# Powers of e behind the first gathers, slots' weights two units later, and the last shared quarter's first product among the last expert's chunks

### What is the reference?

```python
xt = x.reshape(T, D)                                  # T = 1024, D = 256
probs_full = softmax(xt @ gate_w)
top_p, top_i = lax.top_k(probs_full, 2)
for k in range(2):
    e, w = top_i[:, k], top_p[:, k]
    pos = ...                                         # the token's place in its expert
    keep = pos < cap                                  # cap = 160
    buf = zeros((E, cap, D)).at[e, pos_c].set(xt * keep, mode='drop')
    h = gelu(einsum('ecd,edf->ecf', buf, w1) + b1)    # f = 1024
    y = einsum('ecf,efd->ecd', h, w2) + b2
    y = y + einsum('ecr,erd->ecd', gelu(einsum('ecd,edr->ecr', buf, wd)), wu)
    out = out + y[e, pos_c] * keep * w
sh = gelu(xt @ sw1 + sb1) @ sw2 + sb2 + gelu(xt @ swd) @ swu
out = out + 0.2 * sh                                  # x + tanh(g_ffn) * out
```

### What does the change do?

The powers of e on GpSimd stand behind the gathers of experts 0 and 1, and every gather from expert 3's on comes one expert earlier in GpSimd's order. `weights_of_tokens` goes from among unit 2's hidden parts to the stage of unit 3 (u = NQ0), `slot_weights` into unit 5's first product, and `weights_of_slots`, with the scaling of expert 0's rows, to the stage of unit 4. The weights' sums lie in another bank. At the end the last expert's chunk 0 comes straight behind unit 9's second product, then expert 6's transposes, and unit 11's first product is cut in three, the thirds around chunks 1 and 2; ScalarE's and VectorE's orders follow.

```diff
@@ -208,7 +208,7 @@
         LOGITS = MISC[:, 0:NT * 2 * E]
         COUNT = MISC[:, 128:128 + NT * TOPK * E]
         TABLE = MISC[:, 256:256 + 3 * NG]
-        WEIGHTS = MISC[:, 336:336 + 3 * NG]
+        WEIGHTS = ROWS_B[:, 256:256 + 3 * NG]
         COLUMNS = [bank[0:(B - 1) * TB * KD, 288:288 + P] for bank in (MISC, H_PS[2])]
         EVERYWHERE = [bank[:, 416:416 + NT * KD] for bank in (MISC, H_PS[2])]
 
@@ -599,10 +599,16 @@
                     split_w2(u + 1, 1)
                 if not by_rows(u):
                     expert_out(u, 1)
-                gelus(u + 2)
-
-            for c in range(2):
-                split_w2(UNITS - 1, c)
+                if u < UNITS - 3:
+                    gelus(u + 2)
+
+            last = UNITS - 1
+            gelus(last, range(0, 3))
+            w2_high(last, 0)
+            gelus(last, range(3, 6))
+            w2_high(last, 1)
+            wu_high(last)
+            gelus(last, range(6, FU))
             act.wait_ge(added[E - 1], 16 * CH)
             rest = S * (B - 1)
             act.dma_start(out_rows[0:rest, :], acc_rows[0:rest, :]).then_inc(stored, 16)
@@ -689,11 +695,6 @@
             for b in range(1, B):
                 inverse_std(b, mean_var2, rstd2, ln2_stats, ln2_rstd)
 
-            pool.wait_ge(ex_in_done, 2)
-            pool.wait_ge(consts, N_CONST)
-            pool.tensor_tensor(ex[:, :, :].rearrange("p i e -> p (i e)"), euler[:, :, :].rearrange("p i e -> p (i e)"),
-                               ex_in[:, :, :].rearrange("p i e -> p (i e)"), ALU.pow).then_inc(ex_done, 1)
-
             def gather(e):
 
                 if e >= 2:
@@ -722,10 +723,15 @@
             pool.wait_ge(tok_done, 1)
             gather(0)
             gather(1)
+            pool.wait_ge(ex_in_done, 2)
+            pool.wait_ge(consts, N_CONST)
+            pool.tensor_tensor(ex[:, :, :].rearrange("p i e -> p (i e)"), euler[:, :, :].rearrange("p i e -> p (i e)"),
+                               ex_in[:, :, :].rearrange("p i e -> p (i e)"), ALU.pow).then_inc(ex_done, 1)
             gather(2)
+            gather(3)
             for e in range(E):
-                if e + 3 < E:
-                    gather(e + 3)
+                if e + 4 < E:
+                    gather(e + 4)
                 add_rows(e)
 
 
@@ -888,32 +894,29 @@
                         last = pe.matmul(ACC[d][:, 0:EC], wu_st[0:LR, buf, part], hs[0:LR, par, :], start=False, stop=True)
                     last.then_inc(down_ps, 1)
 
-            def down_by_chunks(between):
+            def down_chunk(c):
 
 
                 u = LAST
                 s, buf, par = wset(u), w2_buf(u), u % 2
...
+                n = rows_of(c)
+                part = slice(c * P, c * P + n)
+                dst = (*ACC, ROWS_A)[c][0:n, 0:D]
+                if c < KD:
+                    pe.wait_ge(acc_free, KD * (u - 1) + c + 1)
+                else:
+                    pe.wait_ge(y_banks, CH * (E - 1))
+                for f in range(FT):
                     if c == 0:
-                        pe.wait_ge(h_split, PAIRS * (u + 1))
-                        pe.wait_ge(wu_lo_done, wu_adds(u))
-                    pe.matmul(dst, hs[:, par, part], wu_st[:, buf, :], start=False, stop=True).then_inc(down_ps, 1)
+                        pe.wait_ge(h_split, PAIRS * u + f // 2 + 1)
+                        if f % (FT // 2) == 0:
+                            pe.wait_ge(w2_lo_done, 2 * s + f // (FT // 2) + 1)
+                    products(dst, h_hi[par][:, f, part], h_lo[par][:, f, part], w2_hi[buf][:, f, :], w2_lo[buf][:, f, :],
+                             f == 0, False)
+                if c == 0:
+                    pe.wait_ge(h_split, PAIRS * (u + 1))
+                    pe.wait_ge(wu_lo_done, wu_adds(u))
+                pe.matmul(dst, hs[:, par, part], wu_st[:, buf, :], start=False, stop=True).then_inc(down_ps, 1)
 
             def dispatch(e, g):
 
@@ -921,8 +924,6 @@
                 if e == 0:
                     pe.wait_ge(x2t_done, B)
                 else:
-                    if e == 1:
-                        pe.wait_ge(slot_w_done, 2)
                     pe.wait_ge(xg_lo_done, len(DG) * e + g)
                 for c in cs:
                     n = rows_of(c)
@@ -939,8 +940,6 @@
                 pe.wait_ge(acc_free, KD * (u + 1))
                 if e:
                     pe.wait_ge(y_banks, CH * e)
-                else:
-                    pe.wait_ge(xg_lo_done, len(DG))
                 for bank, chunks in ((ROWS_A, (0, 1)), (ROWS_B, (2,))):
                     for c in chunks:
                         n = rows_of(c)
@@ -972,6 +971,7 @@
             def slot_weights():
 
                 pe.wait_ge(wt_done, 3)
+                pe.wait_ge(xg_lo_done, len(DG))
                 for c in range(NT * TOPK):
                     last = pe.matmul(WEIGHTS, lo_hot[:, c, :], hi_wt[:, c, :], start=c == 0, stop=c == NT * TOPK - 1)
                 last.then_inc(weights_ps, 1)
@@ -1033,15 +1033,24 @@
             down(1, 1, range(3, 6))
             dispatch(0, 1)
             down(1, 1, range(6, FU))
-            up(3, between={4: slot_weights})
-            for u in range(2, UNITS - 2):
+            up(3)
+            for u in range(2, UNITS - 3):
                 e = u + 2 - NQ0
                 if e < E:
                     dispatch(e, 0)
                 down(u, 0, between={FT - 1: lambda: dispatch(e, 1)} if e < E else {})
                 down(u, 1)
-                up(u + 2, between={} if is_shared(u) else {4: lambda: expert_rows(u)})
-            down_by_chunks({})
+                up(u + 2, between={} if is_shared(u) else
+                   {4: lambda: expert_rows(u), 6: slot_weights} if u == NQ0 else {4: lambda: expert_rows(u)})
+            for d in range(KD):
+                down(UNITS - 3, d)
+            down_chunk(0)
+            expert_rows(UNITS - 3)
+            up(UNITS - 1, range(0, 3))
+            down_chunk(1)
+            up(UNITS - 1, range(3, 6))
+            down_chunk(2)
+            up(UNITS - 1, range(6, FU))
             for d in range(KD):
                 down(UNITS - 1, d)
 
@@ -1278,15 +1287,15 @@
                     dve.tensor_scalar(y_sb[0:n, e % 2, c, :], bank[0:n, (c % 2) * D:(c % 2 + 1) * D], slot_w[0:n, col:col + 1],
                                       None, ALU.mult).then_inc(y_banks, 1)
 
-            def last_rows():
+            def last_rows(c):
 
                 e = E - 1
-                dve.wait_ge(added[e - 2], 16 * CH)
-                for c in range(CH):
-                    n, col = rows_of(c), e * CH + c
-                    dve.wait_ge(down_ps, KD * LAST + c + 1)
-                    dve.tensor_scalar(y_sb[0:n, e % 2, c, :], (*ACC, ROWS_A)[c][0:n, 0:D], slot_w[0:n, col:col + 1],
-                                      None, ALU.mult).then_inc(y_banks, 1)
+                if c == 0:
+                    dve.wait_ge(added[e - 2], 16 * CH)
+                n, col = rows_of(c), e * CH + c
+                dve.wait_ge(down_ps, KD * LAST + c + 1)
+                dve.tensor_scalar(y_sb[0:n, e % 2, c, :], (*ACC, ROWS_A)[c][0:n, 0:D], slot_w[0:n, col:col + 1],
+                                  None, ALU.mult).then_inc(y_banks, 1)
 
             tie = [P, NT, E]
             big = [P, NT * TOPK, NG]
@@ -1432,7 +1441,6 @@
             split_hidden(2, 0)
             split_hidden(2, 1)
             split_hidden(2, 2)
-            weights_of_tokens()
             split_hidden(2, 3)
             shared_out(1, [0])
             w1_low(3, 0)
@@ -1444,8 +1452,6 @@
             shared_out(1, [1])
             for p in range(PAIRS):
                 split_hidden(3, p)
-                if p == 2:
-                    weights_of_slots()
 
             for u in range(2, UNITS - 2):
                 e = u + 2 - NQ0
@@ -1455,24 +1461,38 @@
                     split_w1(u + 2)
                 if e < E:
                     dispatch_lo(e, 1)
+                if u == NQ0:
+                    weights_of_tokens()
                 if new_set(u + 1):
                     for c in range(2):
                         split_w2(u + 1, c)
                     split_wu(u + 1)
+                if u == NQ0 + 1:
+                    weights_of_slots()
+                    expert_rows(NQ0)
                 if is_shared(u):
                     shared_out(u)
-                for p in range(3):
+                if u == UNITS - 3:
+                    break
+                for p in range(PAIRS):
                     split_hidden(u + 2, p)
-                if not is_shared(u):
-                    expert_rows(u)
-                for p in range(3, PAIRS):
-                    split_hidden(u + 2, p)
-
-            for c in range(2):
-                split_w2(UNITS - 1, c)
-            split_wu(UNITS - 1)
-            last_rows()
-            shared_out(UNITS - 1)
+                    if p == 2 and u > NQ0:
+                        expert_rows(u)
+
+            last = UNITS - 1
```

(21 more changed lines are left out.)

### What did one profiled run look like?

The page is one execution under the profiler, slowest core; times in us unless marked ns, Lnnn a source line. Parts: engine busy times, 40 slices in busy tenths (PEclk is TensorE's granted clock), DMA queues, the critical chain, the costliest instruction groups (busy, mean ns, idle before and its releaser), DMA issues.

```text
span 243.9 us, 4331 instructions
## 1 busy us (share of the span) xinstructions
PE 217.3 (89%) x1600; PEld 209.1 (86%) x1600; DVE 184.6 (76%) x382; ACT 148.4 (61%) x299; POOL 106.3 (44%) x96
## 2 busy tenths in 40 slices
PE   0286899999998799999999999999999999999950
PEld 0175788899997799999999999999999999999950
DVE  2899997988989579877796895986967958939201
ACT  3596787882477366576594665865955946686000
POOL 4274411211997605000096284482681801806630
PEclk9996599999999999999999999999999999999995
DMA  6798011049312700942736648549349365362481
GB/s 224 248 211 210 3 44 43 26 163 309 110 48 75 291 10 24 259 164 70 274 46 178 231 56 269 143 54 356 59 97 330 44 165 192 43 185 23 45 192 65
DMA packets 26124, 34.02 MB, mean 139 GB/s; under 512 B 4492, under 2 KB 22856, under 8 KB 26056
## 3 DMA queue, kind: packets, MB, share of 16 engines
q1 hardware_dynamic: 21016, 26.67, 34.2%
q0 software_dynamic: 3968, 5.25, 13.1%
q10 hardware_dynamic: 1120, 1.84, 2.3%
HBM read 28.76 MB, written 6.55 MB: 145 GB/s over the span
## 4 chain that ended last, share of the span: by engine, by line
PE 54%; DVE 18%; DMA 11%; issue 5%; POOL 5%; ACT 3%; POOLq 1%; ACTq 1%; SPq 0%; DVEq 0%
PE ps L736 16%; PE ps L738 15%; PE ps L737 15%; POOL acc_rows L716 5%; DMA ctx_sb<-in_ctx_dram 3%; DMA xg<-x_rows,tok_idx 3%; DMA acc_rows<-y_sb,tok_idx 3%; DMA x_sb<-acc_rows 2%; PE ps L932 2%; PE ps L949 2%; DVE h_lo L1236 1%; DVE power L1119 1%; PE ps L888 1%; ACT gl L454 1%; PE ps L765 1%
## 5 line engine op out<-in xcount | busy, mean ns | idle before, releaser
L716 POOL DMA_INDIRECT acc_rows<-y_sb,tok_idx x24 | 45.3, 1888 | 70.5 <-DVE y_sb L1278 63.7
L454 ACT ACTIVATE gl<-ps,bias_t 128x320 f32<-128x320 f32 (+1 forms) x96 | 48.7, 511 | 42.5 <-PE ps L738 42.2
L1236 DVE TENSOR_TENSOR h_lo<-gl,h_hi 128x640 fp32r<-128x640 f32 (+1 forms) x48 | 37.2, 779 | 5.8 <-ACT h_hi L439 4.6
L736 PE MATMUL ps<-xgt_hi,w_hi 128*128 128x320 f32 x128 | 40.3, 315 | 1.2 <-DVE xgt_lo L1264 1.2
L737 PE MATMUL ps<-xgt_lo,w_hi 128*128 128x320 f32 x128 | 39.6, 309 | 0.0
L738 PE MATMUL ps<-xgt_hi,w_lo 128*128 128x320 f32 x128 | 39.6, 309 | 0.0
L703 POOL DMA_INDIRECT xg<-x_rows,tok_idx x24 | 29.8, 1240 | 16.3 <-PE ps L932 9.4
L1234 DVE CAST h_hi<-gl 128x640 fp32r<-128x640 f32 x32 | 15.7, 491 | 25.2 <-ACT gl L454 25.1
L736 PEld LDWEIGHTS ps<-xgt_hi,w_hi 128*128 128x128 f32 x128 | 24.1, 188 | 1.4 <-DVE xgt_lo L1264 1.4
L737 PEld LDWEIGHTS ps<-xgt_lo,w_hi 128*128 128x128 f32 x128 | 24.1, 188 | 0.0
L738 PEld LDWEIGHTS ps<-xgt_hi,w_lo 128*128 128x128 f32 x128 | 24.1, 188 | 0.0
(11 more groups left out here) (203 smaller groups left out, 601.9 us busy)
## 6 DMA issues: line engine op xcount, KB each, us to landing
w_raw<-in_L_ffn_w_dram SPq DMA_DIRECT2D x16, 1024.0 KB, 5.8
w_raw<-in_L_ffn_sw_dram SPq DMA_DIRECT2D x4, 1024.0 KB, 6.7
x_sb<-in_x_dram SPq DMA_DIRECT2D x4, 256.0 KB, 4.7
ctx_sb<-in_ctx_dram ACTq DMA_DIRECT2D x4, 256.0 KB, 5.2
x_rows<-x SPq DMA_DIRECT2D x4, 256.0 KB, 2.1
acc_rows<-x_sb SPq DMA_DIRECT2D x4, 256.0 KB, 3.7
wu_raw<-in_L_ffn_wu_dram SPq DMA_DIRECT2D x3, 256.0 KB
out_dram<-acc_rows ACTq DMA_DIRECT2D x1, 768.0 KB, 4.7
```

The lines of the kernel that those rows point to most:

```text
L454: act.activation(gl[par][:, f, 0:n], src[:, 0:n], ACT.Gelu, bias=bias_t[:, c:c + 1]).then_inc(gelu_done, 1)
L716: pool.indirect_dma_start(out=acc_rows[:, :], out_offset=bass.IndirectOffsetOnAxis(ap=tok_idx[0:n, col:col + 1], axis=0), in_=y_sb[0:n, e ...
L736: pe.matmul(dst, hi, x_hi, start=first, stop=False)
L1236: dve.tensor_tensor(lo, src, hi.bitcast(f32), ALU.subtract).then_inc(h_split, 1)
```

### How long did it take before?

| | |
|---|---|
| Median of three runs | 245.74 us (245.22 to 245.83) |
| The profiled execution | 245.63 us, its span 243.9 us |
| TensorE busy | 217.3 us (89% of the span), granted clock 0.968 in the mean |
| VectorE busy | 184.6 us (76%) |
| ScalarE busy | 148.4 us (61%) |
| GpSimd busy | 106.3 us (44%) |
| Shares of the chain that ended last | PE 54%, DVE 18%, DMA 11%, POOL 5% |

### What happened to the run time?

The kernel now needs 1.7% less time.

The changed kernel takes 241.46 us (241.29 to 241.63, four runs) against 245.79 us before on the same chip: a ratio of 0.9829, interval 0.9812 to 0.9846, which is 4.2 us less. The span of the profiled execution went from 243.9 to 239.7 us.

A forecast was written before the change was run, and what follows sets the result against it. TensorE was taken to set the time in the middle (84 to 228 us), the chain through the scatter-adds at the end. Sum: 245.7 - 1.5 (middle) - 3.5 (end) = 240.7 us, range 239.0 to 243.0.

The forecast's parts named there:

- The middle: Around the first gathers: gathers start about 3.2 us earlier, VectorE reaches low parts about 3.6 us earlier; gain 1.5 us.
- The moved VectorE work costs nothing: Units 3 and 4: moved work of 3.6 and about 2 us meets VectorE's pauses, results used a unit later; no cost.
- The rival: Moved 5.6 us of VectorE work pauses TensorE, adds begun ten microseconds later stay late: 249.8 us; slower given 0.05.
- The end is a chain of scatter-adds: At the end: expert 6's rows scaled near 216.3 us, not 219.8; the last base rows' load moves 3.5 us.
- The last chunk costs nothing: Last expert's last chunk at the end: comes at about 226.8 us, before its add at 228.6; no cost.

### Why the prediction held in its direction and its range, and where it missed

The forecast was 240.7 us, range 239.0 to 243.0; the kernel takes 241.46 us, against 245.79 us before. The main cause of the gain is twofold, and each part was timed alone: in the middle TensorE gets the first expert's rows and their low parts sooner, and at the end the adds of expert 6 start sooner because VectorE scales its rows sooner. With only the powers of e behind the first gathers and the weights two units later, the kernel took 243.84 us, 1.9 us less than before (ratio 0.9922). With only the end reordered it took 243.77 us, 1.7 us less (ratio 0.9932). Both together give 4.2 us (ratio 0.9829). The two misses below pull opposite ways, 0.4 us too little in the middle and 1.1 us too much at the end; that the total is off by only 0.8 us is in part luck.

- **The middle: 1.5 us forecast, 1.9 measured.** The step was that the gathers wait for the powers (until 72.0 us, with the token numbers there at 68.8) and VectorE's string of weights delays the first expert's low parts. That held, though the gathers started 2.7 us earlier and not the 3.2 us forecast. TensorE's idle time from 60 to 84 us fell from 2.2 to 0.7 us. With the powers put back ahead of the gathers and all else changed, the time was 242.31 us, so the gathers' part is about 0.85 us by the medians of two chips; the first expert's first product started 0.82 us later in that trace than in the changed kernel's. The forecast's term was a little small.

- **The moved VectorE work costs nothing: it held.** The 3.6 us string met VectorE's pauses; TensorE was busy in all of the 102.70 us from 108 us to the end of unit 9's second product. The rival, that the late weights delay the scatter-adds to the end, failed: the first add of all came 9.5 us later (131.16 us against 121.68), yet with the middle part alone the first add of expert 6 and the last add of all both came 1.8 us earlier than before.

- **The end is a chain of scatter-adds, started by expert 6's scaling: it held.** With the old order on TensorE, and only this scaling moved one pair of hidden parts forward on VectorE (on top of the middle part), the kernel took 241.49 us, as fast as the whole change. It was VectorE's order that had held back the adds: in the kernel before the transposes stood ready at about 217.3 us and were scaled at 219.8. The Trainium skill (PSUM — Partial Sum Buffer, Engine vs sequencer instructions) says that the queues of ScalarE, VectorE and GpSimd are strictly first in, first out; this trace agrees, since rows that were ready 2.5 us earlier waited for the parts listed ahead of them, while VectorE stood idle for 1.38 us of that time.

- **"The last chunk costs nothing": this step failed.** It took the chunk's end on TensorE as the time at which its add may start. That end came in time, as forecast: the last matmul started at 224.29 us, with the add due at about 226.7 us, when the add before it had been issued. But the rows are added only when VectorE has scaled them. Its list had the high half of the last weights ahead, for which it waited 3.75 us on ScalarE, and behind that four more operations; it scaled the chunk at 227.21 us, and the last add started at 227.95 us after 1.52 us of waiting. So the first add of the last expert came 6.0 us earlier than before, and the last one only 4.6 us; the end part brought 2.4 us on top of the middle (243.84 to 241.46) and not 3.5. With the scaling of that chunk moved ahead of those four operations, the kernel took 239.96 us (ratio 0.9766), 1.5 us less than the changed kernel. That is where the missing part of the gain was.

### What carries over to other kernels?

When a reorder brings a result earlier on one engine, follow it through every in-order list it still has to pass: the time that counts is when the last engine in the chain reaches it, not when the data is ready. Where the end is a chain of dependent transfers, find what starts its first link; here one move of three small VectorE operations did as much for the end as the recast of three engines' orders. A slow operation whose result is needed late belongs behind the short ones that others wait for, on each engine separately.

### What did the runs show of the hardware?

In the kernel before, and in the one with the powers put back ahead of the gathers and all else changed, the issue of each of the first nine gathers on GpSimd took between 0.90 and 1.49 us. With the powers put back, the second gather of expert 0 took 1.49 us, and 0.97 us in the kernel before, at the same place. The timeline with the powers put back, GpSimd and then VectorE (start, duration):

```profile
73.64 1.49 POOL L709 DMA_INDIRECT xg<-x_rows,tok_idx  x1 [0.30 <-issue]
...
73.60 0.69 DVE L1246 TENSOR_TENSOR h_lo<-gl,h_hi 128x512 fp32r<-128x512 f32 x1 [1.44 <-ACT h_hi L439]
...
74.73 1.22 DVE L1210 TENSOR_TENSOR w_lo<-w_raw,w_hi 128x1024 fp32r<-128x1024 f32 x1
```

While the long one ran, VectorE did two subtractions of large operands in the on-chip memory; in the kernel before it did small operations there. That would explain why the powers cost 0.85 us there and not the 0.4 us expected, since TensorE then waited 1.18 us for those rows. The kernel before has gathers beside large subtractions too:

```profile
76.24 0.96 POOL L703 DMA_INDIRECT xg<-x_rows,tok_idx  x1 [0.30 <-issue]
...
93.38 1.91 POOL L703 DMA_INDIRECT xg<-x_rows,tok_idx  x1 [9.44 <-PE ps L932]
...
76.53 1.21 DVE L1200 TENSOR_TENSOR w_lo<-w_raw,w_hi 128x1024 fp32r<-128x1024 f32 x1
...
92.11 2.35 DVE L1200 TENSOR_TENSOR w_lo<-w_raw,w_hi 128x1024 fp32r<-128x1024 f32 x2
```

The one at 76.24 us, with the subtraction begun behind it, took 0.96 us; the one at 93.38 us, with 1.08 us of a running subtraction still to come, took 1.91 us; the long one above had 0.65 us still to come and took 1.49 us. The two long ones thus took what was left of the subtraction and 0.83 to 0.84 us more. The Trainium skill (SBUF — State Buffer, SBUF: two separate sides) states that VectorE and GpSimd share one pair of ports, held by the one that starts first for a whole instruction, also by a VectorE operation with two inputs in that memory against a GpSimd operation that reads it. These rows agree with it, if the issue of a gather counts as such a read; but no run took the subtractions away, so the link is not shown.

TensorE's granted clock was 0.50 from 24 to 30 us in the profile of the kernel before (its 1.2 GHz level) and 1.00 in that of the changed kernel (2.4 GHz), where the two kernels have the same order of work. The clock fell between 18 and 24 us, where its mean was 0.68 in the one and 1.00 in the other and TensorE was busy for 3.40 and 4.16 us. Of the gain between the two profiles it explains at most 0.2 us: the token numbers were ready at 68.8 and 68.6 us.
